# Attention and a routed feed-forward on one core: q and k stacked in 62 rows a head, two heads on the halves of TensorE's rows

## The edit

Of the nine part products six stay (three of the smallest are dropped). With four rows of bias, three of maxima and seven of a coarser mask (blocks of 64 keys) a head takes 62 rows, and head h lies in rows 0 to 63 or 64 to 127 by h % 2. The stacks are filled from SBUF to SBUF in 24 transfers a sequence, into three buffers instead of two. A unit's products lie in one half, and the max bank put behind it in the list uses heads of the other half. The mask of a max bank is added in one matmul of up to 384 columns over all 128 rows instead of one of 128 columns for each block. The weights' columns and the biases are ordered by place on the host, so that two copies at the start go.

```diff
-PROD = PARTS * PARTS * HD
+ROW_TILES, ROWS, SLOTS = 2, 64, 8
+Q_PARTS = (0, 1, 2, 0, 1, 0)
+K_PARTS = (0, 0, 0, 1, 1, 2)
+PROD = len(Q_PARTS) * HD
-CUT = 16
-MAX_ROW = 96
+MAX_ROW = PROD + BIAS_ROWS
+CUT_ROW = MAX_ROW + PARTS
+CUT = 64
+STACKS = 3
...
+def place_of(h):
+    return h % ROW_TILES, h // ROW_TILES
+def rows_of(h, count):
+    tile, slot = place_of(h)
+    return slice(ROWS * tile, ROWS * tile + count), slot
...
-        return 2 * QUAD + hh // 2, hh % 2 * 2 * P, 2 * P
+        return 2 * QUAD + hh % 2, hh // 2 * 2 * P, 2 * P
...
+def max_blocks(n):
+    quad, m = divmod(n, 10)
+    if m < QUAD:
+        return [(quad * QUAD + (m ^ 1), 3, 0)]
+    if m < 2 * QUAD:
+        h = quad * QUAD + (m - QUAD ^ 1)
+        return [(h, 2, 0), (h, 0, 3 * P)]
+    h = quad * QUAD + (m + 1) % 2
+    return [(h, 1, 0), (h + 2, 1, 2 * P)]
...
-    maxes = [f"max{MAX_AT[g] + n}" for n in range(10)]
     jobs = list(JOBS[g])
...
+    keyed, units = [], 0
+    for x in score:
+        if x.startswith("unit"):
+            keyed += [(units / 10, 2, x), (units / 10, 3, f"max{MAX_AT[g] + units}")]
+            units += 1
+        else:
+            keyed.append((units / 10, 1, x))
+    early = {"m": 0.2, "mr": 0.35} if g == 3 else {}
+    keyed += [(early.get(x, (n + 0.5) / len(jobs)), 0, x) for n, x in enumerate(jobs)]
+    in_order = []
+    for at, rank, x in sorted(keyed, key=lambda item: (-(-item[0] * 10 // 1), item[1])):
+        in_order.append(x)
+    return in_order
...
+                def load_stack(st):
+                    buffer, done = st.stack(2), stack_loaded[st.stack(2)]
+                    if st.number + 2 >= STACKS:
+                        sp.wait_ge(S["unit_ready"], st.at(2 - STACKS, SEQ_UNITS, SEQ_UNITS))
+                    for part in range(PARTS):
+                        for w, (stack, order) in enumerate(((qstack[buffer], Q_PARTS), (kstack[buffer], K_PARTS))):
...
+                            for n in range(len(order)):
+                                for tile in range(ROW_TILES):
+                                    if order[n] == part:
+                                        row = ROWS * tile + HD * n
+                                        sp.dma_start(stack[row:row + HD, :, :],
+                                                     parts[tile * HD * SLOTS:(tile + 1) * HD * SLOTS, w, part, :]) \
+                                            .then_inc(done, 16)
...
                     for h, i, col in blocks:
-                        pe.matmul(bank[:, col:col + (i + 1) * P], q[0:MAX_ROW, h, i * P:(i + 1) * P],
-                                  ks[0:MAX_ROW, h, 0:(i + 1) * P], start=True, stop=False)
-                        last = pe.matmul(bank[:, col + i * P:col + (i + 1) * P], identb[:], causal[:],
-                                         start=False, stop=True)
-                    last.then_inc(S["max_ready"], 1)
+                        rows, slot = rows_of(h, MAX_ROW)
+                        pe.matmul(bank[:, col:col + (i + 1) * P], q[rows, slot, i * P:(i + 1) * P],
+                                  ks[rows, slot, 0:(i + 1) * P], start=True, stop=False, skip_group_check=True)
+                    at, mask = ((3 * P, slice(0, P)), (2 * P, slice(0, 2 * P)), (P, slice(P, T)))[n % 10 // QUAD]
+                    pe.matmul(bank[:, at:T], identb[:], causal[:, mask], start=False, stop=True,
+                              skip_group_check=True).then_inc(S["max_ready"], 1)
...
-                                                 kstack[st.par(0)][:, h, kt * P:(kt + 1) * P],
-                                                 qstack[st.par(0)][:, h, kt * P:T], start=True, stop=True)
+                                                 ks[rows, slot, kt * P:(kt + 1) * P],
+                                                 q[rows, slot, kt * P:T], start=True, stop=True)
```

More of the change, by code:

```diff
@@ L27 @@
 PARTS = 3
-PROD = PARTS * PARTS * HD
-PARTS_STORED = 16 * (1 + PARTS)
-BIAS_ROWS = 4
-CUT = 16
-MAX_ROW = 96
-STACK_ROWS = 128
+ROW_TILES, ROWS, SLOTS = 2, 64, 8
+Q_PARTS = (0, 1, 2, 0, 1, 0)
+K_PARTS = (0, 0, 0, 1, 1, 2)
+LOADS = 2 * ROW_TILES * len(Q_PARTS)
+PROD = len(Q_PARTS) * HD
+BIAS_ROWS = 4
+MAX_ROW = PROD + BIAS_ROWS
+CUT_ROW = MAX_ROW + PARTS
+CUT = 64
+STACKS = 3
+STACK_ROWS_IN = 16 * 2 * ROW_TILES
 VW = 32
@@ L42, in bf16_bits, with by_place @@
     return (np.ascontiguousarray(a, np.float32).view(np.uint32) >> np.uint32(16)).astype(np.uint16)
+def place_of(h):
[3 more added lines that the diff above has]
+    return slice(ROWS * tile, ROWS * tile + count), slot
+def by_place(a):
+    a = a.reshape(a.shape[:-1] + (SLOTS, ROW_TILES, HD))
+    n = a.ndim - 3
+    return np.ascontiguousarray(a.transpose(*range(n), n + 1, n + 2, n)).reshape(a.shape[:n] + (C,))
 def stack_constants():
@@ L49, in stack_constants @@
     hi = (pos.view(np.uint32) & np.uint32(0xFFFF0000)).view(np.float32)
-    q = np.zeros((STACK_ROWS - PROD, NH, T), np.float32)
-    k = np.zeros((STACK_ROWS - PROD, NH, T), np.float32)
+    q = np.zeros((ROWS - PROD, NH, T), np.float32)
+    k = np.zeros((ROWS - PROD, NH, T), np.float32)
     q[0:2] = 1
@@ L55, in stack_constants @@
     k[2:4] = 1
-    k[MAX_ROW - PROD:MAX_ROW - PROD + PARTS] = 1
-    free = [*range(PROD + BIAS_ROWS, MAX_ROW), *range(MAX_ROW + PARTS, STACK_ROWS)]
+    k[MAX_ROW - PROD:CUT_ROW - PROD] = 1
     block = np.arange(T) // CUT
[L60 to L64, removed]
+    for r in range(T // CUT - 1):
+        q[CUT_ROW - PROD + r] = block == r
+        k[CUT_ROW - PROD + r] = np.where(block > r, NEG, 0)
+    assert CUT_ROW + T // CUT - 1 <= ROWS
+    return tuple(bf16_bits(a.reshape(-1, SLOTS, ROW_TILES, T).transpose(2, 0, 1, 3)) for a in (q, k))
 def causal_constant():
-    mask = np.triu(np.full((P, P), NEG, np.float32), 1)
-    return bf16_bits(mask)
+    mask = np.zeros((P, QT, P), np.float32)
+    mask[:, (0, 1, 3), :] = np.triu(np.full((P, P), NEG, np.float32), 1)[:, None, :]
+    return bf16_bits(mask.reshape(P, T))
 def max_stage(n):
@@ L100, in par, with stack, loaded @@
         return (self.parity + off) % 2
+    def stack(self, off):
+        return (self.number + off) % STACKS
+    def loaded(self, off):
+        return 16 * LOADS * ((self.number + off) // STACKS + 1)
 def segment(hh, kt):
@@ L188, in attention @@
         identb = sb("identb", [P, P], BF16)
-        causal = sb("causal", [P, P], BF16)
+        causal = sb("causal", [P, T], BF16)
         zeros = sb("zeros", [P, C])
@@ L192, in attention @@
         wq = sb("wq", [P, C])
-        wk = sb("wk", [P, C])
+        wk = wkv_in[:, 0:C]
         wo = sb("wo", [P, C])
@@ L203, in attention @@
         xT = [sb(f"xT{n}", [P, T]) for n in range(2)]
-        qstack = [sb(f"qstack{n}", [P, NH, T], BF16) for n in range(2)]
-        kstack = [sb(f"kstack{n}", [P, NH, T], BF16) for n in range(2)]
+        qstack = [sb(f"qstack{n}", [P, SLOTS, T], BF16) for n in range(STACKS)]
+        kstack = [sb(f"kstack{n}", [P, SLOTS, T], BF16) for n in range(STACKS)]
         vaug = [sb(f"vaug{n}", [P, QT, NH, VW]) for n in range(2)]
@@ L235, in attention @@
         misc = ps("misc")
-        names = """const_loaded masks_loaded late_loaded stack_rows_loaded0 stack_rows_loaded1 const_ready unit_ready max_ready pv_ready xT_ps q_ps k_ps v_ps m_ps y_ps ynT_ps o_ps
+        names = """const_loaded masks_loaded late_loaded stack_rows_loaded0 stack_rows_loaded1 stack_rows_loaded2 const_ready unit_ready max_ready pv_ready xT_ps q_ps k_ps v_ps m_ps y_ps ynT_ps o_ps
             x1T_ps lg_ps exp_done xT_ready qk_high y_kept m_high ynT_ready x1T_ready max_taken rowmax_ready
             qk_split m_rest v_ready y_normed z_ready ln_done rstd_ready logits_kept zeros_set vaug_zeroed rows_zeroed masked qk_low res_biased x1_kept x_loaded0 x_loaded1 stats_passed maxima_passed exp_passed
-            xres_loaded parts_stored max_rows""".split()
+            xres_loaded max_rows0 max_rows1""".split()
         S = {n: sem(n) for n in names}
         x_loaded = [S["x_loaded0"], S["x_loaded1"]]
-        CONSTS, CONSTS_READY = 16 * 5, 7
-        stack_loaded = [[sem(f"stack{n}_loaded{g}") for g in range(NQUAD)] for n in range(2)]
+        CONSTS, CONSTS_READY = 16 * 5, 5
+        stack_loaded = [sem(f"stack{n}_loaded") for n in range(STACKS)]
         def ready(eng, st, job):
@@ L265, in _ @@
                 load("const_loaded", ident[:], io["ident"])
-                load("const_loaded", wq_in, io["q_w"])
+                load("const_loaded", wq[:], io["q_w"])
                 load("const_loaded", wkv_in[:], io["kv_w"])
-                with nc.allow_non_contiguous_dma(reason="biases by (width, head)"):
-                    load("const_loaded", qb[:], io["q_b"].rearrange("(h d u) -> d h u", d=HD, u=1))
-                    load("const_loaded", kb[:], io["kv_b"][0:C].rearrange("(h d u) -> d h u", d=HD, u=1))
+                load("const_loaded", qb[:], io["q_b"].unsqueeze(1))
+                load("const_loaded", kb[:], io["kv_b"][0:C].unsqueeze(1))
```

(71 more changed lines are left out.)

21 lines of the change are left out of this document (6 added, 15 removed).

## The computation

```python
q = (x @ q_w + q_b).reshape(B, T, NH, HD).transpose(0, 2, 1, 3)      # k, v likewise from kv_w, kv_b
att = einsum('bhqd,bhkd->bhqk', q, k) / sqrt(HD) + slope_h * (key - query)
att = where(tril, att, -inf)
y = softmax(att) @ v                                                # heads joined
x1 = layernorm(x + y @ o_w + o_b)
# then 8 experts of width 352, the best two of each token, and a shared one
out = layernorm(x1 + shared(x1) + routed(x1))
```

## The kernel as it stood

| | before |
|---|---|
| device time, median of 3 (lowest to highest) | 1528.87 us (1527.16 to 1531.88) |
| time of the profiled execution | 1530.64 us |
| its span | 1528.6 us |
| mean granted TensorE clock | 0.908 |
| busy: PE, DVE, ACT, POOL | 1200.5, 855.7, 769.8, 605.2 us |
| products for the maxima (L426) | 1024, 272.0 us busy |
| mask added to them (L428) | 1024, 195.4 us busy |
| products for the scores (L444) | 960 recorded, 213.9 us busy |
| weighted sums (L460) | 2048 records, 191.7 us busy |

### Profiler output for the unedited kernel

How to read it: one execution, slowest core, us unless ns; L and a number is a source line. 1 busy time by engine, 2 the same in 40 slices (tenths; PEclk the granted TensorE clock), 3 DMA queues, 4 the chain that set the end, 5 groups by cost and what they waited for, 6 DMA issues and landing times. The chain is left out here.

```text
span 1528.6 us, 30224 instructions
## 1 busy us (share of the span) xinstructions
PE 1200.5 (79%) x9378; PEld 859.6 (56%) x9444; DVE 855.7 (56%) x2155; ACT 769.8 (50%) x1659; POOL 605.2 (40%) x1064
## 2 busy tenths in 40 slices
PE   3799999999999999999743101197999989998875
PEld 1445555455555555555323000097899979998774
DVE  3978877777877777877233000045333335654566
ACT  1266666666666666666711000056566646665332
POOL 0144444434444444444415777400000025552667
PEclk9899999999999999999966555599899989999988
DMA  6643443343343334342115111000122223332222
GB/s 159 144 114 85 100 115 81 94 101 94 89 114 101 82 94 106 82 101 57 32 36 141 53 55 54 33 27 15 45 58 58 58 63 100 104 104 77 64 73 73
DMA packets 144008, 123.63 MB, mean 81 GB/s; under 512 B 21625, under 2 KB 130361, under 8 KB 143674
## 3 DMA queue, kind: packets, MB, share of 16 engines
q1 hardware_dynamic: 128350, 99.14, 25.9%
q0 software_dynamic: 8192, 16.79, 3.8%
q10 hardware_dynamic: 7356, 6.29, 1.7%
HBM read 73.14 MB, written 44.04 MB: 77 GB/s over the span
## 5 line engine op out<-in xcount | busy, mean ns | idle before, releaser
L528 ACT ACTIVATE probs<-scores 128x512 f32<-128x512 f32 x640 | 363.5, 594 | 182.6 <-PE scores L444 177.1
L566 POOL TENSOR_SCALAR_AFFINE_SELECT probs<-probs 128x256 f32<-128x256 f32 (+1 forms) x640 | 237.6, 378 | 372.4 <-ACT probs L528 366.0
L426 PE MATMUL maxed<-kstack,qstack 96*128 96x512 bf16 (+3 forms) x1024 | 272.0, 307 | 25.1 <-DMA kstack<-k_parts 20.5
L992 DVE TENSOR_TENSOR e_hid<-e_gate,e_up_ps 128x352 f32<-128x352 f32 x208 | 108.4, 521 | 279.1 <-ACT e_gate L1250 173.0
L1173 PE MATMUL e_gate_ps<-e_w_in,e_xT 128*128 (+1 forms) x624 | 164.1, 373 | 95.2 <-issue 56.6
L444 PE MATMUL scores<-qstack,kstack 128*128 128x384 bf16 (+3 forms) x960 | 213.9, 295 | 16.9 <-ACT probs L528 13.6
L700 DVE TENSOR_REDUCE maxA<-maxed 128x4 f32<-128x512 f32 x256 | 175.5, 685 | 71.4 <-PE maxed L428 70.9
L1250 ACT ACTIVATE e_gate<-e_gate_ps 128x352 f32<-128x352 f32 x208 | 96.6, 464 | 201.6 <-remote 88.7
L428 PE MATMUL maxed<-causal,identb 128*128 128x128 bf16 x1024 | 195.4, 222 | 0.0
L460 PE MATMUL pv<-probs,vaug 128*32 128x512 f32 (+3 forms) x2048 | 191.7, 447 | 0.1
L426 PEld LDWEIGHTS maxed<-kstack,qstack 96*128 96x128 bf16 x1024 | 101.0, 99 | 149.5 <-issue 59.2
(11 more groups left out here) (159 smaller groups left out, 1752.8 us busy)
## 6 DMA issues: line engine op xcount, KB each, us to landing
qstack<-q_parts SPq DMA_DIRECT2D x64, 288.0 KB
kstack<-k_parts SPq DMA_DIRECT2D x192, 96.0 KB
x_sorted<-zeros SPq DMA_DIRECT2D x32, 288.0 KB, 4.3
e_xs<-x_sorted SPq DMA_DIRECT2D x144, 64.0 KB
y_sorted<-e_raw_down SPq DMA_DIRECT2D x144, 64.0 KB, 1.5
q_parts<-parts SPq DMA_DIRECT2D x16, 384.0 KB
k_parts<-parts SPq DMA_DIRECT2D x48, 128.0 KB
xin<-in_x SPq DMA_DIRECT2D x16, 256.0 KB, 5.1
```

Of the source, the lines that this page charges most:

```text
L426: pe.matmul(bank[:, col:col + (i + 1) * P], q[0:MAX_ROW, h, i * P:(i + 1) * P], ks[0:MAX_ROW, h, 0:(i + 1) * P], start=True, stop=False)
L528: act.activation(probs[g % 2][:, u * T:(u + 1) * T], scores[(UNITS * g + u) % SB][:], ACT.Exp).then_inc(S["exp_done"], 1)
L566: pool.affine_select(out=view, in_=view, compare_op=ALU.is_ge, fill=0.0, base=0, pattern=pattern, channel_multiplier=-1).then_inc(S["maske ...
L992: dve.tensor_tensor(hid[k][:, 0:F], gate[k][:], up_ps[k][:, 0:F], ALU.mult).then_inc(S["hid_done"], 1)
```

## Forecast, written ahead of the run

TensorE was taken to bound attention. From 1528.9 us, a net 2.7 us a sequence (43 over 16) was added and 10 for the smaller first load subtracted: about 1560 us, range 1445 to 1640.

## On the chip

New time over old: 1.007, so slower.

The changed kernel takes 1541.51 us (median of 13 runs), the kernel before 1530.62 us on the same chip: a ratio of 1.007, 95% interval 1.005 to 1.0089. The profiled executions took 1541.07 us (span 1539.0) and 1530.64 us (span 1528.6). The change is slower by some 11 us.

The account below looks back on a forecast made before the run.

Parts of the forecast that it names:

- Both large terms: Attention's loop loses 2.7 us a sequence, 43 over 16; the smaller first load at the start may return some 10 us.
- the sign and the range: Whole kernel: slower, chance 0.55 (faster by over 0.3% 0.39, within 0.3% 0.06); range 1445 to 1640 us.
- TensorE is the bound: Attention: TensorE busy 40.52 of a sequence's 43.70 us, so a step moves with it until VectorE's 34 us stops it.
- the matmuls go out in order: Unit and max bank on opposite halves: only some columns overlap, hiding 12,288 columns of a sequence, 5.5 us.
- Changes of division in the loop: Masks on all rows behind 40 halved pairs: 64 more changes a sequence at about 0.12 us, costing 7.7 us.
- a net loss of 2.7: Attention, per sequence: 5.5 us hidden against 0.5 for masks and 7.7 for changes, net +2.7 us.
- the transfers ... I expect to stay hidden; the smaller first load may return some 10 us: Stack transfers, no longer through DRAM, cost no visible time; the smaller load at the start gains some 10 us.

## Looking back

### Why the forecast had the sign and missed the size

The forecast was 1560 us: 31 more than before, from 43 us lost in the loop and 10 won at the start. The measured time was 11 us more, from a loop that won and a start that lost. Both large terms had the wrong sign, and they partly cancelled; that the sign and the range held was luck and no sign of a right account.

The main cause of the loss is the start. By the time the third sequence's maxima are sent it has lost 25.6 us, which the eleven steps that follow (19.3 us won) do not bring back. The first 12.0 us are a wait: each of the 24 transfers that fill a sequence's stack goes to only 8 rows of SBUF, and the first max product waits for all of them, so it starts at 42.0 us instead of 30.0. In the kernel before it waited only for the first four heads' transfers, 4 of 16. When the first two stacks were filled by as many transfers and bytes into 48 rows each, with the wait for all 24 kept, the first max product started at 30.05 us and the ratio to the kernel before fell from 1.007 to 0.999. Issuing from two queues left it at 43.2 us, and holding back other loads at that time won 3 us only. Another 11.2 us are lost between the first max product and the first exponential, and 2.4 behind it.

Point by point:

- **"TensorE is the bound" in attention's loop: right.** It is busy 41.9 of a step's 45.3 us before and 40.8 of 43.6 after. (The prediction took 43.70 us for a step, a little less than one.)
- **Overlap: the step "the matmuls go out in order", with only the inner 128 columns shared where each side has 384 and 128, failed.** The trace shows both pairs starting together, so there all columns are shared. With unit and max bank put on the same half TensorE was busy 7.8 us a step more; the forecast was 5.5, and all columns of the units would be 9.2.
- **Changes of division in the loop: the mechanism right, the size a third too large.** The forecast was 64 more a sequence at 0.12 us, 7.7 us. With products on all rows, where those changes do not arise, TensorE was busy 5.7 us less than with halves one after the other: 0.09 us each. So overlap beats the changes by 2.1 us where the forecast, with 0.5 us for the mask's further columns, had a net loss of 2.7. Against the kernel before TensorE's busy time fell by 1.1 us a step and the step by 1.7, 19.3 us over eleven steps.
- **The start: the step "the transfers ... I expect to stay hidden; the smaller first load may return some 10 us" failed.** They are hidden in the loop, where TensorE has no wait for the stack, but the first is not: the first max product came 12 us later, 3 of them from other loads at that time. The rows that a transfer reaches were not counted. The Trainium skill (SBUF — State Buffer, Door 1: The DMA port swizzle) states that DMA bandwidth depends on how many of SBUF's ports the partitions reach; the runs agree in direction, with 63 GB/s into 8 rows and 95 into 48 while the transfers were issued.
- **The pace of the start was in no term: the changes of division were priced for the loop alone, and the clock not at all.** From the first max product to the first exponential the kernel before needed 39.1 us and the changed one 50.2. TensorE was busy 47.2 us of that. Until 73 us it ran at the pace of 1.2 GHz (512 columns took 0.61 us, at 66 us too), where the kernel before was down to 0.38 some six us after its first bank. At that pace a bank of 512 columns with its mask took 0.76 us, and 0.53 with products on all rows; at the faster pace it took 0.49 with halves (73.28 to 73.77 us). Two runs shortened the stretch, both without changes between bank and mask: with products on all rows it took 45.3 us, the faster pace coming again after six us, and with banks on halves and the mask on the bank's own half 43.8 us, TensorE busy 31.5. Both waited in it for the second stack, 8.2 and 6.9 us. So the 0.76 us come of the lower clock and of the changes together; the share of each in the 11 us was not told apart.
- **The end was in no term either.** In the last sequence, where units have no max bank beside them, the granted clock was 0.82 against 0.96 before, and the rest took 89.1 us against 82.1. With products on all rows it was 0.98 and 80.9 us.

The loop gains 1.7 us a step although 7.8 us of TensorE's time are hidden, since 5.7 go back to the changes of division. Removing those changes at the mask did not help the loop: TensorE's busy time fell to 39.5 us a step, but its idle time grew from 2.7 to 4.8 and the step took 44.3 us, at a granted clock of 0.91 instead of 0.99. Whether less use of the array or the more frequent waits go with the lower clock there was not told apart.

### What to carry to other kernels

Two products on halves of the rows do run at once (7.8 us of a step here), but each change between halves and all rows cost 0.09 us, 5.7 us of a step. So put together what uses halves, count the changes before counting columns, and count them in the start as well, where nothing streams beside them. A pipeline pays its first fill in full: look at what the first product waits for, and make the first transfers wide in rows, even where the loop hides narrow ones. Look at the granted clock in the start and the end apart from the loop: here it was 0.82 in the last sequence and 0.99 in the loop.

### What the hardware showed that was not expected

- A matmul of one half overtakes an earlier one of the other half. In the instruction order the two score matmuls (384, 128 columns) come before the two of the max bank; they started at 303.71 and 303.88 us, those of the max bank at 303.71 and 303.89. The Trainium skill says that matmuls start and end strictly in program order (TensorE: Matmul & The Clock Gate, Part 3: Packing small matmuls — row/col tiling); in this trace the starts of different halves do not.
- A fully busy TensorE can stay at 1.2 GHz, or fall to it. In the changed kernel's start it was busy without a gap from 45 us and stayed at that pace up to 73; at full speed from 73.3 us, it fell again at 76.3 with no idle time before:

```profile
53.46 2.02 PE L405 MATMUL misc<-xT,wq 128*128 128x512 f32 x2
55.41 0.60 PE L458 MATMUL maxed<-kstack,qstack 52*128 52x512 bf16 x1
...
65.57 0.61 PE L458 MATMUL maxed<-kstack,qstack 52*128 52x512 bf16 x1
...
70.63 1.92 PE L408 MATMUL misc<-wkv_in,xT 128*128 128x128 f32 x8
72.48 0.60 PE L458 MATMUL maxed<-kstack,qstack 52*128 52x256 bf16 x2
73.02 0.34 PE L461 MATMUL maxed<-causal,identb 128*128 128x384 bf16 x1
73.28 0.39 PE L458 MATMUL maxed<-kstack,qstack 52*128 52x512 bf16 x1
...
73.77 0.39 PE L458 MATMUL maxed<-kstack,qstack 52*128 52x512 bf16 x1
...
76.28 0.53 PE L458 MATMUL maxed<-kstack,qstack 52*128 52x384 bf16 x2
76.75 0.39 PE L461 MATMUL maxed<-causal,identb 128*128 128x256 bf16 x1
77.07 0.60 PE L458 MATMUL maxed<-kstack,qstack 52*128 52x384 bf16 x2
```

  The rise followed eight matmuls on all rows and the fall some banks on halves, but two such matmuls at 53.46 us, 2.02 us together, were followed by no rise: 512 columns took 0.60 us at 55.41. Half-filled products alone do not decide it. In the loop with units and banks on the same half, one after the other, the granted clock was 1.00; and with the mask moved to the bank's own half, 384 columns took 0.40 us and no longer 0.61 by 54.20 us, 11.5 after the first bank, also behind some matmuls on all rows. What does decide it was not found.
- The clock row can mislead early in a program. For 50 to 60 us of the changed kernel it gives 1.00, while the matmuls of 512 columns there took 0.60 to 0.61 us, the pace of 1.2 GHz; the duration of a known matmul is the surer reading. The row of the busy-time view, with PEclk third from the end:

```profile
50.00:60.00 10.00, 10.00 (x26) 3.02 (x25) 6.23 (x10) 1.59 (x3) 0.00 (x0) 1.00 0.08 22
```
